# Two routed-expert layers: four bias buffers instead of two, the first weights ahead of the scatter, and the slot-clearing wait behind a barrier

## The chip, the cores and the metric

The kernel runs on one core of one Trainium2 chip. The metric is the time of one execution on the device in microseconds (us), as the median of several runs. Engines are called PE (TensorE matmul), PEld (its weight load), DVE (VectorE), ACT (ScalarE), POOL (GpSimd) and SP (SyncE, which here only issues DMAs).

## The reference

A two-layer transformer over 8 images of 708 tokens, 192 channels. Each layer is an attention and a routed feed-forward part (a mixture of 8 experts, two per token). The change touches only the two feed-forward parts:

```python
# layer 0: gelu experts, top 2 of softmax probabilities
h = jnp.einsum('bsh,ehf->bsef', x, W1) + b1
h = jax.nn.gelu(h, approximate=False)
expert_out = jnp.einsum('bsef,efh->bseh', h, W2) + b2
sel = jnp.take_along_axis(expert_out, topk_idx[..., None], axis=2)
out = jnp.einsum('bskh,bsk->bsh', sel, topk_w)
...
# layer 1: relu experts, plus one shared expert for all tokens
h = jax.nn.relu(jnp.einsum('td,ehd->teh', xf, W1) + b1)
y = jnp.einsum('teh,edh->ted', h, W2) + b2
moe = jnp.einsum('te,ted->td', gates, y)
sh = jax.nn.relu(xf @ sW1.T + sb1) @ sW2.T + sb2
out = moe + 0.1 * K * sh
```

Each expert goes from 192 channels up to 768 and down to 192. Everything is float32.

## The kernel before

The kernel is one hand-written program with semaphores. In order: patch embedding and setup (in it SP clears the DRAM table `slots`), attention 0, routed part m0, attention 1, routed part m1, and after m1 a loop over the shared expert (m1s). A `meet` is a barrier of all five engines.

A routed part first computes gates and a slot for each token and expert choice. POOL then writes the tokens to `slots` (`scatter_gpsimd`, 96 indirect DMAs, line 515; semaphore `sent`). In `slots` each expert's tokens are in tiles of 384 rows. There are 37 tiles (`NTILE`), and two small tables say for each tile t which expert it has and at which row it begins. SP reads a table entry with a register load (`expert(t)`, `row(t)`). Then the routed loop does for each tile:

- SP, `routed_sync`: loads the token rows to `xraw` (two buffers), the expert's W1 to `raw1` and W2 to `raw2` (one buffer each), and the biases to `b1` and `b2` (two buffers each, three DMAs), and stores the result rows back from `ysb`.
- POOL, `routed_gpsimd` and `split`: splits W1 and W2 to a high and a low float32r part (`w1h`, `w1l`, `w2h`, `w2l`, two buffers each), lines 640 and 643.
- PE, `routed_tensor`: body(s) turns the rows of tile s+1 (`turn_in`, line 665, 6 transposes), does `up` of tile s (line 677, 30 matmuls in 6 groups of 5, over 4 PSUM banks), and `down` of tile s-1 (line 688, 54 matmuls in 3 groups of 18).
- ACT, `routed_scalar`: takes the turned rows out of PSUM (`high_in`, lines 717 and 718), waits for the biases of tile s, and applies bias and function to each of the 6 groups of `up`, twice (`hh`, line 727, and `hraw`, line 728). This frees the PSUM banks of `up`.
- DVE, `routed_vector`: the low part of the turned rows (lines 746 and 747), `hl` (line 753), and the eviction of `down` with the second bias (line 773).

The order of SP's queue is written out by hand. For tile t, `all_three` is: `load(t)`, that is rows, W1, W2; then `store(t-3)`; then `biases(t-1)`. W1 of tile t may only be loaded when POOL has split W1 of tile t-1 (semaphore `w1`), and W2 likewise (`w2`); the rows wait until tile t-2 is turned. POOL splits W2 of tile t when `down` of tile t-2 is done, since it overwrites its buffer. SP, POOL, ACT, DVE and PE all repeat a body of two tiles in a loop (`pairs`).

Of the kernel before, what the change touches and what calls it, by code (L numbers as in the profile page):

```python
# [32 lines left out]
C = 192  # L33
# [16 lines left out]
ST = 128  # L50
# [37 lines left out]
def early_fusion(nc, a, out):  # L88
    ctx = ExitStack()
    with ctx:  # L90
# [110 lines left out]
        b1 = sb("b1", [128, 2, FJ], stack=m_stack)  # L201
        b2 = sb("b2", [128, 2, C], stack=m_stack)
# [132 lines left out]
        for k in range(2):  # L335
            n = (NTILE + 1 - k) // 2
            FIRST.update({f"b{k}": 48 * n, f"x{k}": 16 * n, f"yst{k}": 16 * n})
# [218 lines left out]
        def pairs(eng, lo, hi, body):  # L556

            with eng.Fori(0, (hi - lo) // 2) as q:
                for k in range(2):
                    body(q * 2 + lo + k, (lo + k) % 2)  # L560
            if (hi - lo) % 2:
                body(hi - 1, (hi - 1) % 2)

        def steps(eng, n, body, unrolled=False):


            body(-1, 1, True, False, False)
            body(0, 0, True, True, False)
            if unrolled:
                for s in range(1, n - 1):  # L570
                    body(s, s % 2, True, True, True)
            else:
                pairs(eng, 1, n - 1, lambda s, k: body(s, k, True, True, True))
            body(n - 1, (n - 1) % 2, False, True, True)
            body(n, n % 2, False, False, True)
# [16 lines left out]
        def routed_sync(sp, tag, w1_d, w2_d, b1_d, b2_d):  # L592
            for k in range(2):
                ahead(sp, tag, f"yst{k}", 16)
            sp.wait_ge(*at(tag, "tab", 2))
            settle(sp)

            def expert(t):
                return sp.value_load(tab[0:1, 0, bass.ds(t, 1)], min_val=0, max_val=E - 1)

            def row(t):
                return sp.value_load(tab[0:1, 1, bass.ds(t, 1)], min_val=0, max_val=(E + 1) * CAP - SLOTS)

# [11 lines left out]
            def store(t, k):  # L615
                sp.wait_ge(*at(tag, "yb", t * SUBS + 3 * SUBS))
                sp.dma_start(XS[bass.ds(row(t), SLOTS), :].rearrange("(i p) c -> p i c", p=ST), ysb[:, k, :, :]
                             ).then_inc(flag(tag, f"yst{k}"), 16)
# [12 lines left out]
            for t in range(NTILE - 3, NTILE):  # L631
                store(t, t % 2)
                if t == NTILE - 3:
                    biases(NTILE - 1, (NTILE - 1) % 2)
# [10 lines left out]
        def routed_gpsimd(pool, tag):  # L645
# [5 lines left out]
            def body(t, k):  # L651
                pool.wait_ge(*at(tag, "raw1", t * 16 + 16))
                pool.wait_ge(*at(tag, "up", t * FJ + FJ))
                split(pool, tag, "w1", t + 1, raw1[:, :, :], w1h[:, k, :, :], w1l[:, k, :, :])
                pool.wait_ge(*at(tag, "raw2", t * 16 + 16))
                pool.wait_ge(*at(tag, "y", t * SUBS + SUBS))
                split(pool, tag, "w2", t + 1, raw2[:, :, :], w2h[:, k, :, :], w2l[:, k, :, :])
            pairs(pool, 0, NTILE, body)
# [33 lines left out]
        def routed_tensor(pe, tag):  # L692
# [7 lines left out]
            def body(s, k, lead, cur, lag):  # L700
                if lead:
# [29 lines left out]
        def routed_scalar(act, tag, func):  # L731
            ahead(act, tag, "h", 4)

            def body(s, k, lead, cur, lag):
                if lead:
                    high_in(act, tag, s + 1, 1 - k, SLOTS)
                if cur:
                    act.wait_ge(*at(tag, f"b{k}", (s - k) * 24 + 48))
                    settle(act)
                    hidden(act, tag, s, k, k, SLOTS, func)  # L740
# [15 lines left out]
        def routed_vector(dve, tag):  # L756
# [4 lines left out]
            def body(s, k, lead, cur, lag):  # L761
                if lead:
                    low_in(dve, tag, s + 1, 1 - k, SLOTS)
                if cur:
                    hidden_low(dve, tag, s, k, SLOTS)
                if lag:
                    t, kt = s - 1, 1 - k
                    dve.wait_ge(*at(tag, f"b{kt}", (t - kt) * 24 + 48))
                    dve.wait_ge(*at(tag, f"yst{kt}", (t - kt) * 8 + 16))
                    settle(dve)  # L770
                    for i in range(SUBS):
                        dve.wait_ge(*at(tag, "y", t * SUBS + i + 1 + 2 * SUBS))
                        nc.vector.tensor_tensor(ysb[:, kt, i, :], PS[:, 4 + (kt + i) % 2, 0:C], b2[:, kt, :], ALU.add
# [19 lines left out]
        def shared_tensor(pe, tag, before_tag):  # L793
# [5 lines left out]
            def body(s, k, lead, cur, lag):  # L799
                if lead:  # L800
# [9 lines left out]
        def shared_scalar(act, tag, before_tag, func):  # L810
# [3 lines left out]
            def body(s, k, lead, cur, lag):  # L814
                if lead:
# [5 lines left out]
        def shared_vector(dve, tag, before_tag):  # L821
# [4 lines left out]
            def body(s, k, lead, cur, lag):  # L826
                if lead:
# [498 lines left out]
        def _(sp):  # L1326
# [527 lines left out]
```

## Time and profile before

| | |
|---|---|
| median of 3 runs | 6709.75 us (6704.57 to 6725.77) |
| the profiled execution, its time | 6687.6 us |
| its span, first to last instruction | 6685.4 us |
| mean granted TensorE clock | 0.663 of 2.4 GHz |
| PE busy | 3965.9 us (59%) |
| DVE, ACT, POOL busy | 3329.2, 2807.7, 1860.2 us |

Of the span, the routed loop of m0 takes about 2536 to 3405 us, that of m1 about 5461 to 6338 us, and the shared loop ends at about 6580 us. The profile names for each idle stretch of an engine what it waited for last; a wait for several things is put down to the last one. A matmul's duration includes its way through the array, so matmuls overlap, and the distance of their starts tells the pace.

### The profile page before, as it was taken

The page shows a single profiled execution, that of the slowest core. Times are in us where ns is not written, and L with a number is a line of the kernel's source. Part 1 is how long each engine was busy: PE and PEld are TensorE (multiplying, and loading weights), DVE is VectorE, ACT ScalarE, POOL GpSimd, SP SyncE. Part 2 cuts the span into 40 slices and gives each one's busy share as a digit, 9 for nine tenths or more (in the row PEclk, how much of TensorE's full clock was granted, in tenths as well). Part 3 has the DMA queues.
Part 4 walks back from the last instruction along what each step waited for, and adds up shares of the span by engine and source line. Part 5 has one row for each costly group of instructions (what it writes and reads, how often), then busy time and mean ns, then how long its engine had stood idle before and what let it go on. Part 6 is the DMA issues. An engine that isn't in the chain of part 4 may idle for free. (4 is left out here: it accounts for less than half of the span.)

```text
span 6685.4 us, 86171 instructions
## 1 busy us (share of the span) xinstructions
PE 3965.9 (59%) x25700; PEld 3081.9 (46%) x25700; DVE 3329.2 (50%) x6842; ACT 2807.7 (42%) x4321; POOL 1860.2 (28%) x1414
## 2 busy tenths in 40 slices
PE   2676677667666404666621777777774316666692
PEld 2254455445445404666521444444443316666682
DVE  2799999999999502222213444444446112222251
ACT  1687778778776202222210333443333112222251
POOL 0033233223222074333354000000000463333363
PEclk8655555555555556777765777777777557777796
DMA  5200000000000012222211000000000122222211
GB/s 206 90 0 0 0 0 0 0 0 0 0 0 0 5 43 94 87 87 87 91 47 35 1 1 1 1 1 1 1 1 3 27 77 88 86 86 86 72 36 46
DMA packets 194596, 248.54 MB, mean 37 GB/s; under 512 B 79146, under 2 KB 155680, under 8 KB 194326
## 3 DMA queue, kind: packets, MB, share of 16 engines
q1 hardware_dynamic: 126838, 210.14, 9.5%
q0 software_dynamic: 67584, 36.09, 2.5%
q8 instruction: 107, 1.75, 0.1%
q14 instruction: 67, 0.55, 0.0%
HBM read 161.52 MB, written 83.39 MB: 37 GB/s over the span
## 5 line engine op out<-in xcount | busy, mean ns | idle before, releaser
L677 PE MATMUL PS<-tokens_pair,w1h 128*128 128x384 f32 (+1 forms) x1620 | 553.9, 400 | 648.4 <-ACT hraw L728 639.0
L1090 POOL TENSOR_SCALAR pb<-ez,pscale,sc 118x708 bf16<-118x708 f32 x576 | 536.2, 932 | 1254.1 <-DVE pscale L1045 720.6
L515 POOL DMA_INDIRECT slots<-context,slot x192 | 315.6, 1644 | 1918.8 <-issue 1918.8
L897 PE MATMUL PS<-qk,qfix 32*118 32x354 bf16 x1152 | 474.6, 518 | 511.6 <-DVE yi L1020 499.2
L753 DVE TENSOR_TENSOR hl<-hraw,hh 128x384 fp32r<-128x384 f32 (+1 forms) x540 | 303.5, 569 | 897.5 <-ACT hraw L728 896.8
L677 PEld LDWEIGHTS PS<-tokens_pair,w1h 128*128 128x128 f32 x1620 | 361.7, 228 | 673.0 <-ACT hraw L728 662.6
L727 ACT ACTIVATE hh<-PS,b 128x384 fp32r<-128x384 f32 (+1 forms) x540 | 321.7, 596 | 784.7 <-DMA b<-in_m_b 743.0
L962 ACT ACTIVATE nfl<-PS,sbias 118x708 int32<-118x708 f32 x576 | 490.4, 851 | 341.3 <-DVE sbias L1013 341.3
L968 ACT ACTIVATE ez<-yi,sc 118x708 int32<-118x708 int32 x576 | 556.1, 965 | 0.0
L1020 DVE SCALAR_TENSOR_TENSOR yi<-PS,sbias,nfl 118x708 int32<-118x708 f32 x576 | 543.3, 943 | 0.9
L1008 DVE TENSOR_REDUCE smax<-PS 118x1 f32<-118x708 f32 x576 | 510.6, 886 | 39.6 <-PE PS L897 39.6
L908 PEld LDWEIGHTS PS<-identb,pb 118*118 118x118 bf16 x3456 | 399.0, 216 | 271.0 <-issue 227.8
L1026 DVE TENSOR_SCALAR_CACHE_REDUCE ez<-ez 118x708 f32<-118x708 f32 x576 | 505.8, 878 | 0.0
L688 PE MATMUL PS<-w2h,hh 128*128 128x192 f32 (+1 forms) x1620 | 480.5, 297 | 30.0 <-DVE ysb L837 30.0
L908 PE MATMUL PS<-identb,pb 118*118 118x118 bf16 x3456 | 488.3, 314 | 6.3 <-POOL pb L1090 6.3
L688 PE MATMUL PS<-w2l,hh 128*128 128x192 f32 (+1 forms) x1620 | 480.0, 296 | 0.0
L688 PE MATMUL PS<-w2h,hl 128*128 128x192 f32 (+1 forms) x1620 | 477.5, 295 | 0.0
L717 ACT ACTIVATE tokens_pair<-PS 128x384 fp32r<-128x384 f32 (+1 forms) x90 | 44.0, 489 | 1017.6 <-PE PS L665 996.4
L1265 ACT ACTIVATE pexp<-PS 118x708 f32<-118x708 f32 x576 | 406.9, 758 | 149.4 <-PE PS L1191 149.4
L1301 DVE TENSOR_REDUCE nm<-PS 118x2 f32<-118x1416 f32 x288 | 444.1, 1616 | 7.6 <-PE PS L1170 7.6
L975 ACT ACTIVATE pT<-PS 118x708 bf16<-118x708 bf16 x576 | 429.4, 747 | 3.6 <-PE PS L908 3.6
L897 PEld LDWEIGHTS PS<-qk,qfix 32*118 32x118 bf16 x1152 | 153.3, 193 | 595.3 <-DVE yi L1020 514.7
(259 smaller groups left out, 8473.7 us busy)
## 6 DMA issues: line engine op xcount, KB each, us to landing
raw<-in_m_w SPq DMA_DIRECT2D x75, 768.0 KB, 5.0
raw<-in_m_w SPq DMA_DIRECT2D x75, 576.0 KB, 3.7
slots<-zeros SPq DMA_DIRECT2D x81, 480.0 KB, 11.8
xraw<-slots SPq DMA_DIRECT2D x74, 288.0 KB, 3.0
slots<-ysb SPq DMA_DIRECT2D x74, 288.0 KB, 3.3
b<-in_m_b SPq DMA_DIRECT2D x75, 88.5 KB
pat<-in_patches SPq DMA_DIRECT2D x8, 588.0 KB, 3.6
out<-resid SPq DMA_DIRECT2D x8, 531.0 KB
```

The costliest lines, as they stand in the source:

```text
L677: ins = nc.tensor.matmul(PS[:, (2 * k + j) % 4, 0:n], w, XP[:, k, x, 0:n], start=(i == 0), stop=(i == len(parts) - 1))
L688: ins = nc.tensor.matmul(PS[0:rows, 4 + (k + i) % 2, 0:C], h[:, k, j, part], w[:, kw, j, :], start=(j == 0 and p == 0), stop=(j == FJ - 1 ...
L897: ins = nc.tensor.matmul(PS[0:TT, 2 * k + hf, 0:HS], qfix[32 * gi:32 * gi + 32, g, :], qk[32 * gi:32 * gi + 32, 3 + g, hf * HS:(hf + 1) * HS],
L908: ins = nc.tensor.transpose(bank[0:TT, kt * TT:(kt + 1) * TT], pb[:, k, kt * TT:(kt + 1) * TT], identb[0:TT, 0:TT])
L962: A(halves(nfl[:, k, :]), spsum(k), ACT.Identity, bias=sbias[:, k, 0:1], scale=-1.0 / 24.0).then_inc(signal("ia_nt"), 1)
L968: A(ez[:, u % HEADS, :], yi[:, u % 2, :], ACT.Relu, bias=sc[0:TT, 15:16], scale=sc[0:TT, 6:7]).then_inc(signal("ia_z"), 1)
L975: A(pT[:, k, :], PS[:, 4 + k, :].bitcast(BF16)[0:TT, 0:S], ACT.Copy, bias=-128.0).then_inc(signal("ia_ev"), 1)
L1008: V.tensor_reduce(smax[:, k:k + 1], spsum(k), AX.XY, ALU.max).then_inc(signal("ia_max"), 1)
L1020: V.scalar_tensor_tensor(halves(yi[:, k, :]), spsum(k), sbias[:, k, 1:2], halves(nfl[:, k, :]), ALU.add, ALU.add).then_inc(signal("ia_y"), 1)
L1026: V.tensor_scalar(e, e, 2.0 ** (EXPO - 15 - 127), None, ALU.max, ALU.add, accum_out=esum[:, u % HEADS:u % HEADS + 1]).then_inc(signal("ia_ ...
L1090: nc.gpsimd.tensor_scalar(pb[:, u % 2, :], ez[:, u % HEADS, :].bitcast(F32), pscale[:, u % HEADS:u % HEADS + 1], sc[0:TT, 14:15], ALU.mult ...
L1301: V.tensor_reduce(nm[:, t, 2 * q:2 * q + 2], PS[0:TT, 4 * (i % 2):4 * (i % 2) + 4, 0:HS].rearrange("p (u a) n -> p u a n", u=2), AX.XY, AL ...
```

## The change

The diff does four things. (1) `b1` and `b2` get four buffers each, and the biases of tile t are loaded with tile t, ahead of its rows and weights, and no longer behind the load of tile t+1. Before them SP waits that the biases' last user, tile t-4, is done (`yb`). (2) For tile 0 the biases and both weights are issued ahead of the wait for the scatter (`sent`); its rows still behind it. (3) Since the buffer index goes round in four, all engines repeat a body of four tiles (`fours`). (4) In the setup, SP's wait that the clearing of `slots` has landed comes after its first barrier instead of before.

```diff
-        b1 = sb("b1", [128, 2, FJ], stack=m_stack)
-        b2 = sb("b2", [128, 2, C], stack=m_stack)
+        b1 = sb("b1", [128, 4, FJ], stack=m_stack)
+        b2 = sb("b2", [128, 4, C], stack=m_stack)
...
-        def pairs(eng, lo, hi, body):
-
-            with eng.Fori(0, (hi - lo) // 2) as q:
-                for k in range(2):
-                    body(q * 2 + lo + k, (lo + k) % 2)
-            if (hi - lo) % 2:
-                body(hi - 1, (hi - 1) % 2)
+        def fours(eng, lo, hi, body):
+
+            n = (hi - lo) // 4
+            with eng.Fori(0, n) as q:
+                for k in range(4):
+                    body(q * 4 + lo + k, (lo + k) % 4)
+            for s in range(lo + 4 * n, hi):
+                body(s, s % 4)
...
             def load(t, k):
-                if isinstance(t, int) and t == 0:
+                e, r = expert(t), row(t)
+                if not isinstance(t, int) or t >= 3:
+                    sp.wait_ge(*at(tag, "yb", t * SUBS - SUBS))
+                biases_dma(sp, tag, e, k, b1_d, b2_d)
+                first = isinstance(t, int) and t == 0
+                if first:
+                    weights_in(sp, tag, e, w1_d, w2_d, t)
                     sp.wait_ge(*at(tag, "sent", 16 * 2 * NT))
                 sp.wait_ge(*at(tag, "xt", t + 1))
-                sp.dma_start(xraw[:, k, :, :], XS[bass.ds(row(t), SLOTS), :].rearrange("(i p) c -> p i c", p=ST)
-                             ).then_inc(flag(tag, f"x{k}"), 16)
-                weights_in(sp, tag, expert(t), w1_d, w2_d, t)
-
-            def biases(t, k):
-                biases_dma(sp, tag, expert(t), k, b1_d, b2_d)
+                sp.dma_start(xraw[:, k % 2, :, :], XS[bass.ds(r, SLOTS), :].rearrange("(i p) c -> p i c", p=ST)
+                             ).then_inc(flag(tag, f"x{k % 2}"), 16)
+                if not first:
+                    weights_in(sp, tag, e, w1_d, w2_d, t)
...
-            def all_three(t, k):
-                load(t, k)
-                store(t - 3, 1 - k)
-                biases(t - 1, 1 - k)
-
-            load(0, 0)
-            load(1, 1)
-            biases(0, 0)
-            load(2, 0)
-            biases(1, 1)
-            pairs(sp, 3, NTILE, all_three)
+            def both(t, k):
+                load(t, k)
+                store(t - 3, k + 1)
+
+            for t in range(3):
+                load(t, t)
+            fours(sp, 3, NTILE, both)
...
+            meet(sp, "sp")
             sp.wait_ge(signal("cleared"), 16 * rows.shape[0])
-            meet(sp, "sp")
```

On SP, in the middle of the routed loop of m0, the program before has, from the three bias DMAs to the next load of weights, these rows (`xraw` is the buffer of the token rows; ISA and REGISTER_ALU rows compute registers and hold waits):

```order
L586 DMA b1<-in_m0_b1 128x6
L589 ISA
L589 DMA b2<-in_m0_b2 118x192
L589 DMA b2<-in_m0_b2 10x192
L607 REGISTER_ALU
L602 ISA
L602 TENSOR_LOAD tab
L602 ISA x2
L608 ISA
L608 DMA xraw<-slots 128x3x192
```

The changed program has at the same place:

```order
L588 DMA b1<-in_m0_b1 128x6
L591 ISA
L591 DMA b2<-in_m0_b2 118x192
L591 DMA b2<-in_m0_b2 10x192
L615 REGISTER_ALU
L616 ISA
L616 DMA xraw<-slots 128x3x192
L581 ISA
L581 DMA raw1<-in_m0_w1 128x1536
```

The DMAs stand in the same order, but before, the biases ahead of the rows of tile t are those of tile t-2, and now they are those of tile t itself. The register load between biases and rows is gone from here; it stands ahead of the biases.

On SP, at the start of the routed part m0, the program before has:

```order
L608 DMA xraw<-slots 128x3x192
L599 TENSOR_LOAD tab
L599 ISA x2
L579 ISA
L579 DMA raw1<-in_m0_w1 128x1536
L582 ISA
L582 DMA raw2<-in_m0_w2 128x1152
```

and the changed program:

```order
L588 DMA b1<-in_m0_b1 128x6
L591 ISA
L591 DMA b2<-in_m0_b2 118x192
L591 DMA b2<-in_m0_b2 10x192
L581 ISA
L581 DMA raw1<-in_m0_w1 128x1536
L584 ISA
L584 DMA raw2<-in_m0_w2 128x1152
L616 ISA
L616 DMA xraw<-slots 128x3x192
```

The rows of tile 0, which carry the wait for the scatter, were first and are now last.

## Rows read from the trace of the kernel before

**Rows 1.** The page, costliest groups: busy us, mean ns | idle us before, releaser.

```profile
L727 ACT ACTIVATE hh<-PS,b 128x384 fp32r<-128x384 f32 (+1 forms) x540 | 321.7, 596 | 784.7 <-DMA b<-in_m_b 743.0
```

**Rows 2.** Waits in 2640 to 3340 us: total us, times, longest.

```profile
PE PS L677 <- ACT hraw L728: 269.6, 30, 9.4
```

**Rows 3.** Timeline of one pass of m0: start, us, instruction, idle before it.

```profile
2902.86 0.69 PE L677 MATMUL PS<-tokens_pair,w1h 128*128 128x384 f32 x1 [8.72 <-ACT hraw L728]
...
2913.45 0.82 PE L665 MATMUL PS<-ident,xraw 128*128 128x128 f32 x6
...
2913.79 1.15 POOL L640 CAST w2h<-raw 128x1152 fp32r<-128x1152 f32 x1 [14.53 <-PE PS L688]
2914.03 0.42 PE L677 MATMUL PS<-tokens_pair,w1h 128*128 128x384 f32 x1
...
2917.41 0.34 PE L677 MATMUL PS<-tokens_pair,w1l 128*128 128x384 f32 x1
2917.97 0.34 SPq L582 DMA_DIRECT2D raw<-in_m_w  x1
...
2920.49 0.34 SPq L586 DMA_DIRECT2D b<-in_m_b  x1
...
2922.80 0.41 SPq L608 DMA_DIRECT2D xraw<-slots  x1
...
2925.45 0.58 ACT L727 ACTIVATE hh<-PS,b 128x384 fp32r<-128x384 f32 x1 [10.05 <-DMA b<-in_m_b]
```

**Rows 4.** Two evictions of `down`, 18 matmuls apart, in the same pass.

```profile
2909.64 0.36 DVE L773 TENSOR_TENSOR ysb<-PS,b 128x192 f32<-128x192 f32 x1 [1.45 <-PE PS L688]
...
2911.65 0.36 DVE L773 TENSOR_TENSOR ysb<-PS,b 128x192 f32<-128x192 f32 x1 [1.65 <-PE PS L688]
```

**Rows 5.** PE transposes in body 2 and body 35 of each part.

```profile
2581.57 0.82 PE L665 MATMUL PS<-ident,xraw 128*128 128x128 f32 x6
...
3357.98 0.82 PE L665 MATMUL PS<-ident,xraw 128*128 128x128 f32 x6
...
5501.41 0.82 PE L665 MATMUL PS<-ident,xraw 128*128 128x128 f32 x6
...
6289.38 0.82 PE L665 MATMUL PS<-ident,xraw 128*128 128x128 f32 x6
```

**Rows 6.** Shared loop: one pass in busy us (instructions), clock, DMA.

```profile
6390.00:6401.00 11.00, 11.00 (x92) 11.00 (x91) 6.11 (x15) 6.41 (x14) 0.00 (x0) 1.00 0.01 2
```

**Rows 7.** Line 608, the load of token rows, landing times.

```profile
DMA to landing us min/median/max: 2.7/3.0/6.2
```

**Rows 8.** Start of m0: POOL and PE.

```profile
2526.68 1.64 POOL L515 DMA_INDIRECT slots<-context,slot  x1 [0.30 <-issue]
2539.58 1.46 POOL L640 CAST w1h<-raw 128x1536 fp32r<-128x1536 f32 x1 [11.26 <-DMA raw<-in_m_w]
2547.93 3.41 POOL L643 TENSOR_TENSOR w1l<-raw,w1h 128x1536 fp32r<-128x1536 f32 x1 [6.88 <-issue]
...
2551.39 0.69 PE L677 MATMUL PS<-tokens_pair,w1h 128*128 128x384 f32 x1 [7.89 <-POOL w1l L643]
```

**Rows 9.** Start of m1: rows' transposes and first `up`.

```profile
5460.72 1.51 PE L665 MATMUL PS<-ident,xraw 128*128 128x128 f32 x6 [218.87 <-DMA xraw<-slots]
...
5469.84 0.69 PE L677 MATMUL PS<-tokens_pair,w1h 128*128 128x384 f32 x1 [1.51 <-POOL w1l L643]
```

**Rows 10.** Last evictions of m0 and of m1.

```profile
3405.04 0.36 DVE L773 TENSOR_TENSOR ysb<-PS,b 128x192 f32<-128x192 f32 x1 [1.65 <-PE PS L688]
...
6337.69 0.36 DVE L773 TENSOR_TENSOR ysb<-PS,b 128x192 f32<-128x192 f32 x1 [1.66 <-PE PS L688]
```

**Rows 11.** SP's waits in its first two barriers: total us, times, longest.

```profile
SPq L279 <- SPq L279: 1929.7, 2, 1858.7
```

**Rows 12.** Instruction loads in attention 1, 3700 to 4900 us: packets, MB, share.

```profile
q8 instruction: 69, 1.13, 0.4%
```

**Rows 13.** The only DMA queue in use from 2640 to 3300 us, same columns.

```profile
q1 hardware_dynamic: 38104, 57.53, 27.6%
```

More of the change, by code:

```diff
@@ L336, in early_fusion @@
             n = (NTILE + 1 - k) // 2
-            FIRST.update({f"b{k}": 48 * n, f"x{k}": 16 * n, f"yst{k}": 16 * n})
+            FIRST.update({f"x{k}": 16 * n, f"yst{k}": 16 * n})
+        FIRST.update({f"b{k}": 48 * ((NTILE + 3 - k) // 4) for k in range(4)})
         FIRST.update({f"yg{r}": 32 * (NT // RING) for r in range(RING)})
@@ L551, in gathered_vector @@
             dve.wait_ge(*at(tag, "used", RING + NT))
-        def pairs(eng, lo, hi, body):
-            with eng.Fori(0, (hi - lo) // 2) as q:
-                for k in range(2):
-                    body(q * 2 + lo + k, (lo + k) % 2)
-            if (hi - lo) % 2:
-                body(hi - 1, (hi - 1) % 2)
+        def fours(eng, lo, hi, body):
[5 more added lines that the diff above has]
+                body(s, s % 4)
         def steps(eng, n, body, unrolled=False):
-            body(-1, 1, True, False, False)
+            body(-1, 3, True, False, False)
             body(0, 0, True, True, False)
@@ L570, in steps @@
                 for s in range(1, n - 1):
-                    body(s, s % 2, True, True, True)
+                    body(s, s % 4, True, True, True)
             else:
-                pairs(eng, 1, n - 1, lambda s, k: body(s, k, True, True, True))
-            body(n - 1, (n - 1) % 2, False, True, True)
-            body(n, n % 2, False, False, True)
+                fours(eng, 1, n - 1, lambda s, k: body(s, k, True, True, True))
+            body(n - 1, (n - 1) % 4, False, True, True)
+            body(n, n % 4, False, False, True)
         def weights_in(sp, tag, e, w1_d, w2_d, t):
@@ L653, in body @@
                 pool.wait_ge(*at(tag, "up", t * FJ + FJ))
-                split(pool, tag, "w1", t + 1, raw1[:, :, :], w1h[:, k, :, :], w1l[:, k, :, :])
+                split(pool, tag, "w1", t + 1, raw1[:, :, :], w1h[:, k % 2, :, :], w1l[:, k % 2, :, :])
                 pool.wait_ge(*at(tag, "raw2", t * 16 + 16))
                 pool.wait_ge(*at(tag, "y", t * SUBS + SUBS))
-                split(pool, tag, "w2", t + 1, raw2[:, :, :], w2h[:, k, :, :], w2l[:, k, :, :])
-            pairs(pool, 0, NTILE, body)
+                split(pool, tag, "w2", t + 1, raw2[:, :, :], w2h[:, k % 2, :, :], w2l[:, k % 2, :, :])
+            fours(pool, 0, NTILE, body)
         def turn_in(pe, tag, t, k, x, rows):
@@ L700, in body @@
             def body(s, k, lead, cur, lag):
+                k = k % 2
                 if lead:
@@ L735, in body @@
                 if lead:
-                    high_in(act, tag, s + 1, 1 - k, SLOTS)
+                    high_in(act, tag, s + 1, 1 - k % 2, SLOTS)
                 if cur:
-                    act.wait_ge(*at(tag, f"b{k}", (s - k) * 24 + 48))
+                    act.wait_ge(*at(tag, f"b{k}", (s - k) * 12 + 48))
                     settle(act)
-                    hidden(act, tag, s, k, k, SLOTS, func)
+                    hidden(act, tag, s, k % 2, k, SLOTS, func)
             steps(act, NTILE, body)
@@ L799, in body @@
             def body(s, k, lead, cur, lag):
+                k = k % 2
                 if lead:
@@ L814, in body @@
             def body(s, k, lead, cur, lag):
+                k = k % 2
                 if lead:
@@ L826, in body @@
             def body(s, k, lead, cur, lag):
+                k = k % 2
                 if lead:
```

19 lines of the change are left out of this document (9 added, 10 removed).

## The prediction

> **What bounds the kernel now.** I began with the page's list of costly groups and read its last column, idle time, rather than busy time. There ACT's line 727 sat idle 743.0 us until a bias DMA, in 73 or 74 passes 10 us each [rows 1]. The next view is the waits in the steady part of m0 [rows 2]: in 30 passes PE waits 269.6 us for ACT's `hraw` at line 677, 9.0 each. So ACT's wait is handed on to PE, which is the engine with the most work in a pass. POOL's row in the timeline shows 14.5 us of waiting for PE [rows 3]: POOL follows and has room.
>
> The timeline of one pass shows how the wait comes about [rows 3]. PE ends `down` of tile t-2 and begins its transposes at 2913.45; call this moment T. It does four groups of `up` of tile t, the last matmul starting at T+3.96, and then has no free PSUM bank, because ACT has not begun on tile t. POOL splits W2 from T+0.34 and is done at about T+4.3; only then does SP get past its wait and issue W2 of the next tile (T+4.52), the store and the biases (the first at T+7.04). ACT starts at T+12.0. So the biases of tile t are late because they stand in SP's queue behind a transfer that waits for POOL. They are small; it is their place that costs.
>
> **The pass without the wait.** Three parts of PE's pass have their pace in the rows at full clock. The transposes take 2914.03 - 2913.45 = 0.58 us. `up`: from 2914.03 to 2917.41 are 19 intervals, 3.38 us, so 0.178 with the slow first one; 30 matmuls make 5.3 us [rows 3]. `down`: 18 matmuls between two evictions take 2.01 us, so 54 take 6.03 us [rows 4]. The sum is **P0 = 11.9 us**. The shared loop does the same work on 354 instead of 384 columns without any bias wait; one 11.00 us stretch, about one of its passes, is PE busy all through at a granted clock of 1.00 [rows 6]. This is the row nearest to the pass to come, and 11.0 there against 11.9 here fits the sizes (354/384 of the `up` and somewhat less `down`). A pass now takes (3357.98 - 2581.57)/33 = 23.53 us in m0 and (6289.38 - 5501.41)/33 = 23.88 in m1 [rows 5].
>
> The rest of today's pass is the idle 8.7 to 9.0 us and a slow clock behind it. After the idle stretch PE needs from 2902.86 to 2913.45 = 10.59 us of the earlier pass for 10 matmuls of `up` and 54 of `down`, which at full pace take 1.75 + 6.03 = 7.8. So 2.8 us a pass are matmuls at 1.2 GHz behind the gap. 11.9 + 8.9 + 2.8 = 23.6 closes the account. Without the gap both go.
>
> **What is late next.** Freed of the biases, ACT begins after its `high_in`, about T+2, and is done by about T+8 of 11.9; in the shared loop ACT is busy 6.41 and DVE 6.11 of 11.0 us with the same instructions, and neither holds PE [rows 6]. POOL splits W2 in about 4.0 us (2913.79 to just before 2917.97 [rows 3]) and W1 in 1.46 + 3.41 and a hand-over, 5.1 [rows 8]: 9.1 a pass, room again. The chain that has almost none is the token rows of tile t+1's successor. Their DMA stands behind the same W2 wait. Now it is issued at T+9.35, and in half of the passes some 0.3 later for the loop's branch. The changed queue has the same three register loads and the same store and biases between W2 and rows, so I keep T+9.4. With the median landing of 3.0 us [rows 7] the rows are there at **X = 12.4** after T, and PE wants them at T+11.9. A late pass makes the next one early, since the next rows count from the earlier T: with D(n) = max(D(n-1), D(n-2) + X) + P0 the passes alternate 11.9 and 12.4 and the mean is (X + P0)/2 = **12.15 us**. A gap of half a microsecond I take not to slow the clock.
>
> **The sum, part by part.**
> Middle: 33 passes x (23.53 - 12.15) = 375.5 us in m0, and 33 x (23.88 - 12.15) = 387.1 in m1; together 762.6.
> Start of m0: POOL issues its last scatter at 2526.68 + 1.64 = 2528.3 and now finds W1 landed; it splits then instead of at 2539.58. If the 6.88 us before its first subtraction stay, `w1l` is done at 2540.1 instead of 2551.3 [rows 8]. Then the turned rows of tiles 0 and 1 are what PE waits for, and `up` of tile 0 begins at about 2541.7 instead of 2551.39: 9.7 us. From there to body 2 it took 30.2 us (2551.39 to 2581.57 [rows 5]); without bias waits it is 5.3 + 2.8 (the clock still low) + 0.6 + 5.3 + 6.0 = 20.0, so 10.2 more: 19.9 in all.
> Start of m1: the split was hardly late there (1.51 us idle). The transposes of tile 0 at 5460.72 take 1.51, ACT and DVE about 2.2 more, the transposes of tile 1 again 1.5, so `up` begins at about 5466, 3.8 earlier [rows 9]. From there to body 2 the 31.6 us become the same 20.0, 11.6 more: 15.4.
> Ends: from body 35 to the last eviction, 47.1 us in m0 and 48.3 in m1 [rows 5, 10]; with 12.15 + 11.3 + 6.0 = 29.5 it is 17.6 and 18.8 less.
> The clearing's wait: behind it SP waited 1929.7 - 1858.7 = 71 us in the first barrier for others [rows 11]. It was not the last to come, so moving the wait is worth nothing, and that slack of 71 us is what covers it; without the slack it would be worth the landing of the last clearing DMA at most. The table is first written in the scatter, some 2000 us later.
> The bias loads themselves, the `yb` wait ahead of them (the store before it has waited for the same tile) and the extra code outside the loops cost nothing: SP ends a pass's issues at about T+11 and then sits until T+23.6 + 4.5.
> Total: 762.6 + 19.9 + 15.4 + 36.4 = **834 us**. Against the profiled execution's own 6687.6 this gives 5854; it lies 22 below the median of the runs, and against that median of 6709.75 it gives **5876 us**.
>
> **Rivals.**
> (a) The token rows come later than 12.4, since the transfers of a pass, 27.6% of the engines' time today [rows 13], will take about 54%. The landing was 6.2 us at worst [rows 7]; then X = 15.6, the pass 13.75 and the time 5876 + 66 x 1.6 = 5982. For it: the pass is denser, and W1 is issued right behind the rows. Against: the order of the queue is the same, and W2 has landed by then. Chance 0.18 for a pass of 12.6 to 14, times of 5907 to 5990.
> (b) W1's single raw buffer: a landing of 6.2 like the longest of the rows' DMA [rows 7], split 5.1, about 0.4 between, is 11.7 a pass, just under P0. If the splits slow down beside a busy DVE, a pass of 13 gives 5932. Chance 0.04.
> (c) The clock stays low for part of each pass though the gap is gone. Then 2.8 us a pass remain, 66 x 2.8 = 185, and the time is 6061. Against it is the shared loop at 1.00 [rows 6]. Chance 0.04.
> (d) The four-tile bodies are loaded anew at each turn of the loop, 8 turns a part, 16 in all. In attention 1, whose loop is longer, 69 instruction packets move in 1200 us [rows 12]; between 2640 and 3300, with two-tile bodies of some 360 matmuls and weight loads on PE, that queue does not appear [rows 13]. If each turn costs as much as the unexplained gap of 6.88 us on POOL [rows 8], it is +110 and 5986. Chance 0.06. The Trainium skill, Runtime: NRT & Kernel Launch, section Instruction fetch mechanics, says that a taken branch to code outside the loaded pages stalls until it is fetched, and that PE's store holds 2048 instructions; by its size the four-tile body (about 720 matmuls and weight loads) still fits, so by the page this rival is void for PE. The packets of attention 1 agree that long loops are reloaded; no row here shows where the limit lies.
> (e) The other side, slower than before: the same reload, with a full stall of all engines. It decides only from 834/16 = 52 us a turn. The longest gap that could be a code load is 6.88. Chance 0.02.
> (f) The change does not do what it says: behind the biases ACT has another wait that ends as late. Then only the start of the parts is left, about 25 us, and the time is 6685. Against it: ACT's other conditions (bank filled, `down` of t-2 done, rows turned) are all met by T+2 in the timeline. Chance 0.02.
>
> **How the numbers follow.** The forecast (pass 11.9 to 12.5) has 0.64 and by itself 5850 to 5900: 66 x 0.25 = 17 below with X at or under P0, 66 x 0.35 = 23 above. The low end of the range goes a little further, since the profiled execution lay 22 below the median for reasons I can't see: 5845. Upward it takes in (a), (b) and most of (d): 5985. What is left out, (c), (e), (f) and the rest, is about 0.1, and as much again for what I overlook. About 0.3% is what a measurement of this kernel tells from no change, 20 us. Faster than that: all but (e) and (f), 0.96; the same 0.02; slower 0.02.
>
> **What would show it.** In the changed profile ACT's idle before line 727 for a bias DMA should be near zero, and PE's idle before `up` for `hraw` too. PE's transposes should follow each other by 11.9 and 12.4 in turn, with short waits for `xraw<-slots`; the granted clock in the loops should be near 1.00; POOL's wait for `down` should shrink from 14.5 to about 3 us a pass. The POOL split of tile 0 should begin right behind the last scatter. At 200 us nothing should differ. The forecast is wrong if PE shows one new wait of over a microsecond in each pass (rows, W1 or ACT), if instruction packets appear every fourth pass with a gap on PE, or if the clock falls between.

## The result, and the profile after

The changed kernel takes 6059.65 us (median of 4 runs, 6034.77 to 6071.6) against 6711.23 (4 runs, 6704.57 to 6725.77) for the kernel before: ratio 0.902, 95% interval 0.899 to 0.906. That is 652 us less, where 834 were forecast (5876 us, range 5845 to 5985). The direction was right, the size was not: the range ends 75 us below the result.

The page of the changed kernel, its busy times, and from its list of costly groups the lines of `hl` and of the two stages of PE (busy us, mean ns | idle us before, releaser):

```profile
span 6064.1 us, 85556 instructions
...
PE 3878.8 (64%) x25700; PEld 3002.9 (50%) x25700; DVE 3655.8 (60%) x6842; ACT 2807.6 (46%) x4321; POOL 1893.7 (31%) x1414
...
L755 DVE TENSOR_TENSOR hl<-hraw,hh 128x384 fp32r<-128x384 f32 (+1 forms) x540 | 635.8, 1232 | 35.2 <-ACT hraw L730 32.7
...
L689 PE MATMUL PS<-w2h,hh 128*128 128x192 f32 (+1 forms) x1620 | 467.8, 289 | 135.8 <-DVE ysb L775 106.4
...
L678 PE MATMUL PS<-tokens_pair,w1h 128*128 128x384 f32 (+1 forms) x1620 | 477.5, 349 | 1.5 <-ACT hraw L730 1.5
```

The reader is to see two things. PE's idle before `up`, the bound of before [rows 2], is 1.5 us in the whole execution, and ACT's idle for a bias DMA [rows 1] is gone: in the whole execution ACT waits for none ahead of this line. But PE now has a new wait, before `down` (line 689), for an eviction by DVE; and DVE is busy 3655.8 us instead of 3329.2 with the same instructions. The line that grew is `hl`: 1232 ns each.

How much one `hl` took before is shown by the groups of DVE in 2640 to 2950 us of the kernel before:

```profile
L753 DVE TENSOR_TENSOR hl<-hraw,hh 128x384 fp32r<-128x384 f32 x78 | 43.5, 558 | 159.4 <-ACT hraw L728 159.4
```

The same view of the changed kernel, all engines; below it are POOL's two splits of W1:

```profile
L755 DVE TENSOR_TENSOR hl<-hraw,hh 128x384 fp32r<-128x384 f32 x126 | 167.1, 1385 | 4.1 <-ACT hraw L730 3.4
...
L644 POOL TENSOR_TENSOR w1l<-raw,w1h 128x1536 fp32r<-128x1536 f32 x21 | 74.7, 3557 | 4.2 <-POOL w1h L641 4.2
...
L641 POOL CAST w1h<-raw 128x1536 fp32r<-128x1536 f32 x21 | 37.6, 1789 | 0.0
```

In the mean `hl` went from 558 to 1385 ns, POOL's cast of W1 from 1.46 [rows 8] to 1.79 us. Both read SBUF at the same time, and `hl` is the only instruction of DVE in this loop with two SBUF inputs; those that take one input from PSUM kept their duration (the eviction 354 ns here).

The mean hides what happens to one `hl`. The view of the tile `hl` in the same stretch (durations in ns: least, median, longest):

```profile
L755 DVE TENSOR_TENSOR hl<-hraw,hh x126: 542/546/3848, 2645.4 to 2946.4; 128x384 fp32r<-128x384 f32 x126
```

Over half keep their old duration. Of the 126, 59 take 0.77 us or more, and each of these ends 0.41 to 0.43 us after the end of one of POOL's splits: they wait until that instruction of POOL is over. In the whole execution this holds for 205 of the 206 `hl` over 0.6 us; in the kernel before only 7 of 540 are longer than 0.7 us.

One pass of the changed kernel, the timeline of DVE, POOL and PE (start, us, instruction, idle before it):

```profile
2905.04 0.82 PE L666 MATMUL PS<-ident,xraw 128*128 128x128 f32 x6
...
2908.17 8.52 DVE L755 TENSOR_TENSOR hl<-hraw,hh 128x384 fp32r<-128x384 f32 x6
...
2909.31 1.81 POOL L641 CAST w1h<-raw 128x1536 fp32r<-128x1536 f32 x1
2911.30 3.56 POOL L644 TENSOR_TENSOR w1l<-raw,w1h 128x1536 fp32r<-128x1536 f32 x1 [0.18 <-POOL w1h L641]
...
2914.80 0.27 PE L689 MATMUL PS<-w2h,hl 128*128 128x192 f32 x1
2916.72 0.62 DVE L775 TENSOR_TENSOR ysb<-PS,b 128x192 f32<-128x192 f32 x2
2917.14 0.53 PE L689 MATMUL PS<-w2h,hh 128*128 128x192 f32 x1 [2.07 <-DVE ysb L775]
2917.46 0.41 PE L689 MATMUL PS<-w2l,hh 128*128 128x192 f32 x1
...
2921.09 1.48 PE L666 MATMUL PS<-ident,xraw 128*128 128x128 f32 x6
```

Six `hl` take 8.52 us, where 6 x 0.56 = 3.4 would do. The third of them, shown alone, waits out `w1l` and ends 0.43 us behind it (2915.29, against 2911.30 + 3.56 = 2914.86):

```profile
2911.46 3.83 DVE L755 TENSOR_TENSOR hl<-hraw,hh 128x384 fp32r<-128x384 f32 x1
```

The first two evictions of `down` stand behind them on DVE and run only at 2916.72. The third group of `down` needs a PSUM bank that one of them frees, so PE waits 2.07 us. Its 18 matmuls then run in 2917.14 to 2921.09 = 3.95 us where 2.01 was their time at full clock [rows 4]. The busy times by stretch (columns: PE, PEld, DVE, ACT, POOL, then clock, DMA share, GB/s) show that clock:

```profile
2912.00:2916.00 4.00, 3.07 (x28) 2.90 (x26) 4.00 (x3) 0.78 (x2) 2.86 (x1) 1.00 0.38 123
2916.00:2918.00 2.00, 0.86 (x4) 0.86 (x5) 1.31 (x4) 0.00 (x0) 0.00 (x0) 0.75 0.82 245
2918.00:2920.00 2.00, 2.00 (x11) 2.00 (x11) 0.00 (x0) 0.00 (x0) 0.00 (x0) 0.50 0.83 305
```

The granted clock falls to 0.50 (1.2 GHz) behind the wait and is back at 1.00 by 2924. The pass is 16.05 us, the one after it 14.23 (2935.32). The mean from body 2 to body 35 is 14.63 in m0 and 14.71 in m1 (first and last transposes 2568.70 and 3051.43, 5199.36 and 5684.76), against 12.15 forecast. In the waits from 2640 to 2950 us (total, times, longest) PE has two:

```profile
PE PS L689 <- DVE ysb L775: 32.4, 22, 2.1
...
PE PS L666 <- DMA xraw<-slots: 3.4, 5, 1.7
```

32.4 us in 21 passes is 1.5 each. The mean granted clock there is 0.94: 12% of 14.6 us at half speed cost 0.9. With 11.9 for the work and 0.2 for the rows that makes 14.5 of 14.6.

The landing of the token rows is the other number that moved, from 3.0 [rows 7] to:

```profile
DMA to landing us min/median/max: 2.8/4.4/6.5
```

Theory: (1) DVE's two-input `hl` and POOL's splits block each other once ACT no longer waits, and the evictions behind `hl` hold PE. Underneath stands (2): the rows' later landing, which costs little as long as (1) makes the pass long. Rivals: the denser DMA traffic slows everything; PE's clock alone; or the rows are the main cause.

### The profile page after: what moved, and what is told of

Same layout as the page of the kernel before. It is cut to its first block and busy times, and to the rows that moved or that the text cites. A ratio compares the mean times of both kernels' runs of the same rounds, so it can differ in the third digit from the quotient of the medians.

```text
span 6064.1 us, 85556 instructions
## 1 busy us (share of the span) xinstructions
PE 3878.8 (64%) x25700; PEld 3002.9 (50%) x25700; DVE 3655.8 (60%) x6842; ACT 2807.6 (46%) x4321; POOL 1893.7 (31%) x1414
## 5 line engine op out<-in xcount | busy, mean ns | idle before, releaser
L755 DVE TENSOR_TENSOR hl<-hraw,hh 128x384 fp32r<-128x384 f32 (+1 forms) x540 | 635.8, 1232 | 35.2 <-ACT hraw L730 32.7
L689 PE MATMUL PS<-w2h,hh 128*128 128x192 f32 (+1 forms) x1620 | 467.8, 289 | 135.8 <-DVE ysb L775 106.4
L678 PE MATMUL PS<-tokens_pair,w1h 128*128 128x384 f32 (+1 forms) x1620 | 477.5, 349 | 1.5 <-ACT hraw L730 1.5
L689 PE MATMUL PS<-w2h,hl 128*128 128x192 f32 (+1 forms) x1620 | 464.3, 287 | 0.0
L689 PE MATMUL PS<-w2l,hh 128*128 128x192 f32 (+1 forms) x1620 | 464.1, 287 | 0.0
L923 PEld LDWEIGHTS PS<-vb,pT 118*118 118x118 bf16 x3456 | 415.5, 223 | 2.8 <-ACT pT L980 2.8
L923 PE MATMUL PS<-vb,pT 118*118 118x16 bf16 x3456 | 415.6, 244 | 2.1 <-ACT pT L980 2.1
## 6 DMA issues: line engine op xcount, KB each, us to landing
slots<-zeros SPq DMA_DIRECT2D x81, 480.0 KB, 13.5
```

The costliest lines, as they stand in the source:

```text
L678: ins = nc.tensor.matmul(PS[:, (2 * k + j) % 4, 0:n], w, XP[:, k, x, 0:n], start=(i == 0), stop=(i == len(parts) - 1))
L689: ins = nc.tensor.matmul(PS[0:rows, 4 + (k + i) % 2, 0:C], h[:, k, j, part], w[:, kw, j, :], start=(j == 0 and p == 0), stop=(j == FJ - 1 ...
L755: nc.vector.tensor_tensor(hl[:, k, j, 0:n], hraw[:, (2 * k + j) % 4, 0:n], hh[:, k, j, 0:n].bitcast(F32), ALU.subtract).then_inc(flag(tag, ...
L923: ins = nc.tensor.matmul(PS[0:TT, 6 + h // 6, (h % 6) * D:(h % 6 + 1) * D], pT[:, k, kt * TT:(kt + 1) * TT], vb[:, kt, h * D:(h + 1) * D], ...
```

## The experiments

Ratios are to the kernel before; intervals are 95%.

### The operand in PSUM

ACT writes its second result back over its PSUM bank, so that `hl` has one SBUF input:

```diff
-                pe.wait_ge(*at(tag, "h", t * FJ + j + 1))
+                pe.wait_ge(*at(tag, "lo", t * FJ + j + 1))
...
-                nc.scalar.activation(hraw[:, r, 0:n], PS[:, r, 0:n], func, bias=b1[:, kb, j:j + 1]
+                nc.scalar.activation(PS[:, r, 0:n], PS[:, r, 0:n], func, bias=b1[:, kb, j:j + 1]
...
-                nc.vector.tensor_tensor(hl[:, k, j, 0:n], hraw[:, (2 * k + j) % 4, 0:n], ...
+                nc.vector.tensor_tensor(hl[:, k, j, 0:n], PS[:, (2 * k + j) % 4, 0:n], ...
```

> The changed kernel, but ACT writes the second copy of the hidden values back over its PSUM bank instead of into hraw in SBUF, and DVE's hl subtraction reads it there, so that this instruction has one SBUF input and one PSUM input; PE waits for hl before it reuses the bank. Theory A (DVE's two-SBUF-input subtraction and POOL's splits shut each other out): hl falls from 1232 ns mean to 540 to 580, PE's wait before down's third group (about 2.05 us a pass) is gone, the pass falls from 14.6 to 12.1 to 12.4, and the time to about 5890 (5870 to 5920). Theory B (the denser transfers slow DVE) and theory C (something else in a denser pass, PE's or ACT's SBUF traffic, slows it): hl stays above 1000 ns in the mean, the pass at 14 to 15 and the time at about 6060.

Measured: 5969.14 us (5950.75 to 5988.32), ratio 0.888 (0.886 to 0.890), 90 less than the change but 49 above the upper end of what I expected. Its group of `hl` in 2640 to 2950 us:

```profile
L755 DVE TENSOR_TENSOR hl<-PS,hh 128x384 fp32r<-128x384 f32 x136 | 75.8, 557 | 50.3 <-ACT PS L730 49.9
```

PE's only wait in the same stretch:

```profile
PE PS L666 <- DMA xraw<-slots: 23.5, 13, 3.2
```

`hl` is back at 557 ns and the wait for the eviction is gone from PE, but the token rows are the new wait. The timeline of two passes:

```profile
2703.19 0.82 PE L666 MATMUL PS<-ident,xraw 128*128 128x128 f32 x6
2717.28 1.09 PE L666 MATMUL PS<-ident,xraw 128*128 128x128 f32 x6 [2.03 <-DMA xraw<-slots]
2730.78 0.82 PE L666 MATMUL PS<-ident,xraw 128*128 128x128 f32 x6
```

14.09 and 13.50 us. In the second PE waits for nothing and has 11.9 us of work; but from 2718 to 2721 it runs at a granted clock of 0.50. So this wait of 2.03 us cost 1.6 more. From body 2 to body 35 the mean pass is 13.8 us in m0 and 13.9 in m1, where 12.1 to 12.4 was expected: the cure of `hl` was right, and the rows behind it were not in the expectation.

### Splits of 16 columns

From tile 2 on POOL splits only 16 columns of each block of W1 and W2, and all buffers and DVE's operands stay as changed.

```diff
+            if small:
+                raw, hi, lo = raw[:, :, 0:16], hi[:, :, 0:16], lo[:, :, 0:16]
```

> The changed kernel, but from tile 2 of each routed part on POOL splits only 16 columns of each half or group of W1 and W2, so the weights of all later tiles are those of the first two; all DMAs and all other work stay. Theory A: with POOL nearly idle hl is 540 to 580 ns and the pass 11.9 to 12.2 (the rows are issued earlier too, since W2's wait ends sooner). Theories B and C: hl stays above 1000 ns.

Measured: 5867.43 us, one run. Its group of `hl` in 2650 to 2950 us:

```profile
L759 DVE TENSOR_TENSOR hl<-hraw,hh 128x384 fp32r<-128x384 f32 x151 | 84.3, 559 | 47.3 <-ACT hraw L734 46.5
```

The busy times of the same stretch:

```profile
2650.00:2950.00 300.00, 300.00 (x2274) 299.83 (x2274) 139.49 (x278) 168.84 (x350) 27.61 (x100) 1.00 0.53 176
```

With both inputs in SBUF and POOL almost idle, `hl` is 559 ns. PE is busy all through at clock 1.00, and its transposes follow each other by 11.89 us (2749.43, 2761.33, 2773.22): the P0 = 11.9 of the prediction. The rows land after 4.4 us here too, but are not waited for: SP's wait for the split of W2 ends earlier and they are issued earlier.

### Weight loads of an eighth

From tile 2 on an eighth of the columns of W1 and W2 is loaded, and POOL splits whole buffers.

```diff
+            n1, n2 = (F, C) if isinstance(t, int) and t < 2 else (96, 24)
```

> The changed kernel, but from tile 2 of each routed part on SP loads only an eighth of W1 and W2; POOL's full splits and all other work stay. Theory A: hl stays at 1200 to 1400 ns, the pass at 14 to 15 and the time at 6030 to 6070. Theory B (transfers slow DVE): hl near 570 ns and the time near 5890.

Measured: 6031.59 us, one run. `hl` is 1366 ns and PE's wait for the eviction 27.3 us in 300 (2650 to 2950 us), with DMA engines busy 23% instead of 43%. The landing of the rows is 4.2. So the traffic is not what slows DVE, and hardly what delays the rows.

### The evictions in the middle of `hl`

DVE does four `hl`, the first eviction, and then the other two; nothing becomes faster by itself.

```diff
-                    hidden_low(dve, tag, s, k % 2, SLOTS)
+                    hidden_low(dve, tag, s, k % 2, SLOTS, range(4) if lag else range(FJ))
...
+                        if i == 0 and cur:
+                            hidden_low(dve, tag, s, k % 2, SLOTS, range(4, FJ))
```

> The changed kernel, but DVE evicts down's first group after the fourth hl subtraction instead of after the sixth; the work is the same. If the new wait hurts through DVE's order (theory A's second half: PE waits for an eviction that stands behind six slowed subtractions), hl stays at 1200 to 1400 ns, PE's wait for ysb goes to under 0.5 us a pass, the pass falls to 12.3 to 13 and the time to 5890 to 5950. If DVE as a whole is too slow, the wait only moves and the pass stays at 14 to 15.

Measured: 5961.3 us (5946.9 to 5973.5), ratio 0.888 (0.886 to 0.890). `hl` stays at 1316 ns in 2640 to 2950 us, but PE's wait for the eviction is 6.0 us in 10 times and the one for the rows 21.5 in 21. The granted clock there is 0.99 where it was 0.94, though only DVE's order changed: the slow clock followed the wait, and the rival of the clock alone is out. The pass is 13.5 us in m0 (12.3 to 13 expected) and the time 11 above my range, again for the rows. So it is through the eviction behind it that the slow `hl` costs; taking away either gives the same 90 to 98 us, and leaves the rows.

### The rows behind W2

The operand in PSUM as above, and the rows of tile t+1 are issued directly behind W2 of tile t:

```diff
+                weights_in(sp, tag, e, w1_d, w2_d, t)
...
+                if not isinstance(t, int) or t + 1 < NTILE:
+                    rows(t + 1, k + 1)
```

> The changed program with hraw kept in PSUM, and with the rows of tile t+1 issued directly behind W2 of tile t, ahead of the store and the next biases. Theory (with DVE's lock gone, what is left over 11.9 us a pass is that the rows are issued at T+9.4 and land 4.4 us later, as the waits of the run with hraw in PSUM show, 23.5 us in 13 of 22 passes): the rows are now issued some 4 us earlier, PE's wait for them is gone even if the landing stays at 4.4, the pass is 11.9 to 12.1, and the time falls from 5969 by 66 x 1.6 = 105, to 5850 to 5890. First rival (the landing follows the crowd on the queue, and rows issued behind W2 land as much later as they are issued earlier): the wait for rows stays near 1 us a pass and the time is 5940 to 5970. Second rival (not the rows but the weights' path bounds the pass, since W2, rows, store, biases and W1 share one chain): the wait moves to w1l at the first up, pass 12.5 or more, time above 5910.

Measured: 5849.4 us (5837.01 to 5856.88), ratio 0.8717 (0.8704 to 0.8731). This is the fastest kernel of the study. The register load of the row address now stands directly ahead of the rows' DMA, so this edit changes the distance too: the landing is 3.8 us. Its busy times in 300 us:

```profile
2650.00:2950.00 300.00, 300.00 (x2274) 300.00 (x2273) 137.69 (x279) 170.42 (x356) 221.03 (x102) 1.00 0.56 174
```

Three of its transposes in the timeline:

```profile
2704.32 0.82 PE L669 MATMUL PS<-ident,xraw 128*128 128x128 f32 x6
2716.21 0.82 PE L669 MATMUL PS<-ident,xraw 128*128 128x128 f32 x6
2728.10 0.82 PE L669 MATMUL PS<-ident,xraw 128*128 128x128 f32 x6
```

PE waits for nothing, 11.89 us a pass, at the highest DMA share of all (0.56). Both rivals fell.

### The rows behind W2, alone

The changed kernel with the same edit of SP's queue, `hraw` in SBUF.

> The changed program with nothing but the rows of tile t+1 issued directly behind W2 of tile t; hraw stays in SBUF, so DVE's hl still stands beside POOL's splits. Theory (two independent causes: the slow hl holds down's third group, and the rows are late by 1 to 2 us once that is gone): moving the rows alone gives little, since in the changed program PE waits for rows only 3.4 us in 300; hl stays at about 1380 ns, the wait for the eviction at 25 to 35 us in 300, and the time is 6030 to 6060. Rival (the late rows are the main cause, and the slow hl is hidden behind them): the time falls to 5930 or lower. If the clock rises with fewer waits: about 6000.

Measured: 6075.6 us (6068.53 to 6084.53), ratio 0.905 (0.903 to 0.907), no gain over the change, and 16 above the upper end of what I expected. `hl` 1428 ns, PE's wait for the eviction 32.5 us. So the two causes stand one behind the other:

| median us | rows in place | rows behind W2 |
|---|---|---|
| `hraw` in SBUF | 6059.65 | 6075.6 |
| `hraw` in PSUM | 5969.1 | 5849.4 |

Moving the rows is worth 120 us once DVE no longer holds PE, and nothing before.

### Why the rows land later

The order of DMAs around the rows is that of before [rows 3], but their distances aren't: the bias DMAs now end 0.25 us ahead (before 1.1, and 1.4 to 1.5 in the passes with the loop's branch), and W1 is issued 0.6 behind (before 1.2), since two register loads between them moved. I put them back in the run with the operand in PSUM, one at a time and then both:

```diff
-                e, r = expert(t), row(t)
+                e = expert(t)
...
                 biases_dma(sp, tag, e, k, b1_d, b2_d)
+                r = row(t)
...
-                    weights_in(sp, tag, e, w1_d, w2_d, t)
+                    weights_in(sp, tag, expert(t), w1_d, w2_d, t)
```

> The run with hraw in PSUM, with the register load of the row address moved back between the biases and the rows, where the program before had it. The rows' landing is 3.0 us before the change and 4.4 behind it. Theory A (the rows land late because the bias DMAs end only 0.25 us ahead of them): the median landing goes back to about 3.0 to 3.4. Theory B (they land late because W1 is issued 0.6 us behind them instead of 1.2): it stays at 4.2 to 4.6. Either way the time stays within 5930 to 5985, since the rows are issued some 0.8 later.

> The run with hraw in PSUM, with a second register load of the expert between the rows and W1, so that W1 is issued about 1.2 us behind the rows as in the program before, while the biases stay 0.25 us ahead of them. Theory A (biases close ahead): the median landing of the rows stays at 4.2 to 4.6 us and the time at 5955 to 5985. Theory B (W1 close behind): it goes back to 3.0 to 3.4, X to about 12.8, and the time falls to 5910 to 5940. Both in part: about 3.7.

> The run with hraw in PSUM, with both register loads: the rows' address between biases and rows, and a second load of the expert between rows and W1. Alone they gave landings of 3.7 and 4.2 us against 4.4 without either. Theory (the landing of the rows follows what stands close ahead and behind on the queue, both add): 3.0 to 3.5 us. Rival (part of it is the denser traffic as such, 46 per cent of the DMA engines' time against 28): it stays at 3.6 or above.

| | landing, median us | time us (one run each but the first) |
|---|---|---|
| neither | 4.4 | 5969.1 |
| gap ahead | 3.7 | 5929.6 |
| gap behind | 4.2 | 5953.7 |
| both | 3.3 | 5885.2 |

For the landing both distances count, the one to the biases more. The gap ahead alone gave 3.7, between my two theories (3.0 to 3.4, or 4.2 to 4.6): each held in part. The near 0.3 that remains to 3.0 is left to the denser traffic or to chance, which no run tells apart; the two later runs on the program before have 3.1. With both, the forecast's pattern appears:

```profile
2716.66 0.87 PE L667 MATMUL PS<-ident,xraw 128*128 128x128 f32 x6 [1.25 <-DMA xraw<-slots]
2728.60 0.82 PE L667 MATMUL PS<-ident,xraw 128*128 128x128 f32 x6
2741.73 0.87 PE L667 MATMUL PS<-ident,xraw 128*128 128x128 f32 x6 [1.07 <-DMA xraw<-slots]
```

11.94 and 13.13 in turn, and the clock is 1.00 in all of 2650 to 2950 us: these waits of 1.0 to 1.7 us did not lower it. That makes up over half of the 84 us between the first and the last row of the table: with the operand in PSUM alone the clock was 0.95 in 2640 to 2950 us, which is 10% of a pass of 13.8 us at half speed, some 0.7 us; the shorter waits make the other 0.5. The Trainium skill, DMA: Bandwidth & Descriptors, section Queues, rings and completion order, says that a DMA's semaphore lands only after every earlier write from the same DMA engine. That a DMA close ahead delays the landing agrees with it. The delay by the one behind needs another cause, which no run here shows.

### The parts alone

Four biases and bodies of four, without the early weights and with the clearing's wait where it was:

> The changed program without the early first weights and without the moved clearing wait: four bias buffers and the bodies of four tiles alone. If the bias order is the whole of the gain in the middle and at the ends, and the early weights give 10 to 20 us at the start of m0 and nothing in m1: 6070 to 6085 against 6060 of the change. If the early weights are worth nothing (their start in m0 only brings the split and DVE together sooner): 6055 to 6065. If they matter more than thought, since they shift the whole loop's phase: above 6100.

Measured: 6059.39 us (6047.1 to 6063.17), ratio 0.902 (0.901 to 0.904): the same as the whole change, as far as four runs of each tell: the interval of the change is 0.3%, some 20 us, to either side. The early weights alone, on the program before:

```diff
+                    weights_in(sp, tag, expert(t), w1_d, w2_d, t)
                     sp.wait_ge(*at(tag, "sent", 16 * 2 * NT))
```

> The program before with only the first weights of each part issued ahead of the wait for the scatter. Theory: body 2 of m0 begins some 10 us earlier after its first transposes (30.05 us in the change, 40.66 with four biases alone) and nothing changes in m1 (32.97 and 33.50), so the time is 8 to 12 us lower, 6698 to 6706, at the edge of what is measured. Rival (the start is given back in the first passes, as the equal times of the change and of four biases alone suggest, 6059.65 and 6059.39): no difference, 6708 to 6716.

Measured: 6691.26 us (10 runs), ratio 0.9975 (0.9963 to 0.9987), 18 us less. From the first transposes to body 2 it takes 2570.27 - 2535.89 = 34.4 us in m0 and 33.1 in m1, where before it was 45.2 (2581.57 - 2536.38) and 40.7 [rows 5, 9]: 10.8 + 7.6 = 18.4, as much as the medians differ. (The two profiled executions are only 3 us apart, since attention 1 took 11 us longer in the one with early weights.) Both theories missed, since m1 gains too. And the operand in PSUM alone, on the program before:

> The program before with hraw kept in PSUM. Theory (the slow hl costs only where the pass is short; before, the bias wait of 9 us covers it): 6705 to 6720, no difference. Rival (DVE's slow hl beside POOL was a part of every pass already, hidden in the averages): lower by more than 20 us.

Measured: 6720.75 us (10 runs), ratio 1.0012 (0.9999 to 1.0025): no gain, as the theory said, at the upper end of its range (6720). The cure is worth nothing while ACT waits for biases. The clearing's wait was not run alone.

## Why the prediction was wrong, point by point

**The bias wait.** Right. The idle before `up` is gone [rows 2], with it 8.7 to 9.0 us a pass. Rival (f) is out.

**P0 = 11.9.** Right: 11.89 in two runs. The row of the shared loop [rows 6] was good for PE.

**What is late next: DVE.** This is the step that failed, and it put DVE's part at nothing: "in the shared loop ACT is busy 6.41 and DVE 6.11 of 11.0 us with the same instructions, and neither holds PE". The shared loop has no POOL work beside it (0.00 in the same row); its weights are split once. The routed loop has 9.1 us of splits a pass. I took DVE's 0.56 us a `hl` from a loop where its neighbour is silent, and POOL's from one where ACT's wait kept the two apart. I named the collision once, for POOL (rival (b)), and not for DVE, where it cost. What the runs showed in its place: `hl` at 1385 ns in the mean, a wait of 1.5 us a pass of PE for the eviction behind it, and 0.9 us of slow clock behind the wait, together nearly the whole of the 2.5 us by which the pass of 14.6 exceeds 12.15. My own sign of being wrong, one new wait of PE of over a microsecond in each pass, came true, with DVE in place of the rows, W1 or ACT that I named. The price stood in the trace of before: at the start of m0, behind ACT's first wait for the biases (17.84 us, to 2562.35), DVE's work falls on POOL's splits, and its timeline has

```profile
2564.74 2.45 DVE L753 TENSOR_TENSOR hl<-hraw,hh 128x384 fp32r<-128x384 f32 x3 [19.06 <-ACT hraw L728]
...
2568.51 2.33 DVE L753 TENSOR_TENSOR hl<-hraw,hh 128x384 fp32r<-128x384 f32 x2 [0.39 <-ACT hraw L728]
```

2.33 us for two, beside a cast of POOL that began at 2568.50. And in the whole execution the view of the tile `hl` has

```profile
L753 DVE TENSOR_TENSOR hl<-hraw,hh x540: 518/558/3829, 2564.7 to 6560.2; 128x384 fp32r<-128x384 f32 x148, 128x354 fp32r<-128x354 f32 x32
```

The longest is more than a whole `w1l` [rows 8]; the median of 558 hid it. The Trainium skill says this, in SBUF — State Buffer, section Who interferes with whom: a DVE operation with two SBUF inputs and a GpSimd operation that reads SBUF contend for a shared pair of ports, and this is an exclusive lock. The runs agree: 1385 ns beside the splits, 559 without them, 557 with one input in PSUM; and the ends of the long `hl`, 0.41 to 0.43 us behind the end of a split, show that the one waits for the whole instruction of the other.

**What is late next: the rows.** The forecast kept the landing of 3.0 us. It became 4.4 for a reason that I had before me: the order listing shows the register load gone from between biases and rows, and I counted it for the issue time but not for the landing. With 4.4, X is 9.41 (the median issue after T in 2640 to 2950 us) + 4.4 = 13.8 in place of 12.4. By itself that would be a pass of (13.8 + 11.9)/2 = 12.85. With the operand in PSUM the mean pass was 13.8 us, since the gap of "half a microsecond", which I took "not to slow the clock", was one of 2 in every other pass, and the clock fell behind it. In the changed kernel it is hidden behind the first cause, 3.4 us in 310. To come to the forecast both had to be cured: the operand in PSUM gave back 90 us, and the rows behind W2 then another 120.

**The sum.** Each term from the transposes of body 2 and 35, the first transposes (2538.65 and 5166.39 after) and the last evictions (3084.74 and 5716.48), against [rows 5, 9, 10] and, for the first transposes of m0, 2536.38:

| us | forecast | measured |
|---|---|---|
| middle of m0 and m1 | 375.5 + 387.1 | 293.7 + 302.6 |
| start of m0, of m1 | 19.9, 15.4 | 15.1, 7.7 |
| ends | 17.6 + 18.8 | 13.8 + 16.6 |
| clearing, code, loads | 0 | none seen |
| total | 834 | 649.5 |

Of the 184 us that are missing, 166 are the middle of the two parts, 66 passes of 2.5 us. The start of m1 has the same cause at its worst, six `hl` in 14.13 us beside POOL's first splits:

```profile
5175.49 14.13 DVE L755 TENSOR_TENSOR hl<-hraw,hh 128x384 fp32r<-128x384 f32 x6 [0.58 <-ACT hraw L730]
```

Outside the loops the profiled execution gave back 24 us in attention 1 (SP's wait for its end 1426.3 before, 1450.3 after). I don't count it to the change: over the profiles of the twelve experiments the same wait lies between 1426.3 and 1451.8, and both kernels that keep the old loop have 1434.1 and 1437.7.

**The start of m0.** The split began right behind the last scatter, at 2530.54, and the 6.88 us gap stayed (7.35), as forecast. Alone, on the program before, the early weights are worth 18 us. In the changed program the medians do not show them, but the two profiles do: body 2 of m0 comes 10.6 us sooner after the first transposes than without them (30.05 and 40.66), and the loops do not give this back (33 passes of m0 took 482.7 us with them and 486.5 without, those of m1 485.4 and 490.7). What hides it in these two executions is attention 1, SP's wait for its end 1450.3 and 1434.7 us. So the early start is likely worth some 10 us here too; four runs of each kernel do not settle it.

**Clearing.** Nothing, as forecast: SP's first two barriers took 1929.6 in all and 1859.4 at the longest [rows 11].

**Rivals.** (a) The event came, hidden behind DVE in the changed kernel. Where DVE is cured it gave a pass of 13.8 and 5969 us, within the rival's own 5907 to 5990. But its main reason, the denser transfers, was hardly the cause (4.2 us with the DMA engines busy 23%); the distances on the queue were. (b) void: POOL waits for PE 108.0 us in 310, so it kept room. (c) came in part, as a consequence of the new wait: 0.94 in the loops. Its time of 6061 is the measured one by luck: of the 2.5 us a pass that the forecast lacks only 0.9 is the clock. (d) void: 3 and 1 packets of instructions moved in the two queues from 2640 to 3080 us, some seven turns of the loop. (e), (f) void. The one that came, an exclusion between DVE and POOL, was not among them.

With both causes out the time is 5849.4; the forecast's own sum for a pass of 11.9 is 5876 - 17 = 5859. Its parts agree one by one with that run's profile: the starts gave 19.3 and 17.3 us (19.9 and 15.4 forecast), the ends 17.7 and 18.9 (17.6 and 18.8). The arithmetic held; two of its inputs were taken from places where they were free of neighbours.

## What to carry to other kernels

When a wait is removed, two engines that it kept apart may meet: for each instruction that will newly run beside another engine's, look at which memories both read, and read the longest duration in the old trace, not the median. Where a mean has grown, look at single instructions: here over half of them had not changed, and the ends of the others named what they waited for. Put one input of a two-input DVE operation in PSUM if GpSimd works on SBUF beside it. And when two causes stand one behind the other, test them in all four combinations: the second cure here was worth nothing alone and 120 us behind the first.

## What the hardware showed unexpectedly

- The exclusion is one of whole instructions: a long `hl` ends 0.41 to 0.43 us after the end of a split of POOL, and the others take 0.54 to 0.6 us (2640 to 2950 us). DVE lost more than POOL: 827 ns on average for each `hl` (1385 - 558), against 0.32 us for each cast of W1 and 0.14 for `w1l`; the other two splits of POOL kept their 1.15 and 2.68 us.
- A register load of about 0.8 us between two DMAs on one queue is not lost time: with two of them the rows were issued later and landed so much sooner (3.3 for 4.4 us) that the kernel ran 84 us faster (one run).
- Waits of PE up to 1.67 us left the granted clock at 1.00 (the run with both gaps). Of those near 2 us some were followed by a stretch at 0.50, as the 2.03 at 2717.28 with the operand in PSUM, and some not: behind the 2.02 at 2885.60 of the same run the clock stayed at 1.00 (2884 to 2898 us), and the pass took 12.79 us, not 13.50. What decides between them stays open.
